# Three TensorE steps of a transformer kernel cut into four 32-column tiles each

## The chip, the cores and the metric

The kernel runs on one NeuronCore of a Trainium2 chip. The metric is the device time of one execution in microseconds (us). TensorE does the matrix products and writes them to PSUM (eight banks), VectorE, ScalarE and GpSimd work beside it, SyncE issues most DMAs. Engines run on their own queues and meet at semaphores.

## The reference, cut to what matters

Four layers run over x of shape (4, 1024, 128), each followed by a residual addition and a layer norm: a Mamba2 mixer with an MLP, a dense top-2 mixture of 8 experts, attention with 16 heads of 8 dimensions and a relative position bias, and a top-2 mixture of 8 experts with a capacity of 512 rows each. The change lies in what follows attention's softmax, in the third layer's output projection and in the fourth layer's routing:

```python
# third layer, after softmax(scores + bias) @ v, heads put side by side
return out @ w_out + b_out                      # (B*L, 128) @ (128, 128)
...
# fourth layer, routing
scores = jax.nn.softmax(xf @ w_gate, axis=-1)   # (B*L, 128) @ (128, 8): the logits
weights, idx = jax.lax.top_k(scores, TOP_K)
flat_e = idx.reshape(-1)
oh = jax.nn.one_hot(flat_e, N_EXP, dtype=jnp.int32)
pos = (jnp.cumsum(oh, axis=0) * oh).sum(-1) - 1 # place in the expert's queue: the rank sums
valid = pos < CAPACITY
```

## The kernel before

All of it is one program; each engine's instructions are written out in the order in which it runs them. The four sequences (batches, `B = 4`) pass through the first two layers, interleaved. Then comes the attention stage, a loop over 256 steps (`step`): per batch 8 halves (`n`: 4 groups of 4 heads, 2 halves of the queries) of 8 key tiles (`kt`) each.

A step has two parts, and in each part TensorE issues, in this order: `pv_burst` (the exponentials times v of two steps earlier: 4 float32 matmuls of 256 columns, one for each head), `weight_matmul` (scores transposed, keys on the partitions: 4 bfloat16 matmuls of 512 columns), on some steps one of the extra pieces below, `score_pair` (two groups of 4 bfloat16 matmuls, for the maxima), and another `weight_matmul`. All of these are in groups of four (`COL_GROUPS = 4`, `COLS = 32`): each matmul has 32 columns of weights and writes 32 partitions of PSUM, a quadrant of its own. VectorE reduces each `score_pair` to row maxima (L2033), ScalarE takes the exponentials of each `weight_matmul`'s result (L1400). TensorE waits for the reduction of two pairs earlier (`s_max`) and for the exponentials of two groups earlier (`p_ready`).

While batch b is in the attention stage, what follows attention for batch b-1 is done in between, by `after_attention` (L990), in the first part of a step, between `weight_matmul` and `score_pair`. For n = 0 the head outputs are transposed, for n = 1 and 2 (kt = 4) they are multiplied by the projection's weights (`heads_projected`, L970: one half of the tokens each, four matmuls of 128 x 128), for n = 3 the layer norm's result is transposed, for n = 4 the router's logits are taken (`route1`, L980, through `route`: 8 matmuls, one for each token tile, whose moving side is 8 columns wide), and for n = 6 the rank sums (`rank_sums`, L984: two bfloat16 matmuls with a triangle and with ones, over the 64 columns of the picks). These have the full 128 columns of weights, and so have the transposes (`transposes`, L581) and `keep_clock` (L596: matmuls whose result isn't used). One extra piece, the transpose of the row maxima's shift (`shift_transpose`, L921), has 32 columns.

VectorE takes up the results: `heads_added` (L2171, waits for `proj_out` and for `res_bias`, the bias that GpSimd adds), `route_logits` (waits for `route_psum`), `ranked` (L2175, waits for `rank_psum`). From the ranks GpSimd computes the row places and scatters the batch's rows to the experts' inputs, 16 indirect DMAs a batch (L1592), and then adds the bias for the next batch (L1576).

For the last batch, b = 3, no attention is left to work beside: `heads_turned`, `heads_projected`, `kept_turned`, `route1` and `rank_sums` follow one another after the loop (L1043 to L1052), each waiting for the engine before it. Then come the experts and the final sums.

Of the kernel before, what the change touches and what calls it, by code (L numbers as in the profile page):

```python
# [27 lines left out]
NT = L // P  # L28
HALF = L // 2
HT = NT // 2  # L30
# [8 lines left out]
E = 8  # L39
# [21 lines left out]
COLS = 32  # L61
COL_GROUPS = P // COLS
# [56 lines left out]
def build(nc, t):  # L119

    with ExitStack() as ctx:
        def sb(name, shape, dt=F32):
            return ctx.enter_context(nc.sbuf_tensor(name, shape, dt))
# [18 lines left out]
        ones16 = sb("ones16", [P, P], BF16)  # L142
        upto = sb("upto", [P, P])
        after = sb("after", [P, P])
        before16 = sb("before16", [P, P], BF16)
# [20 lines left out]
        w_route1 = sb("w_route1", [P, E])  # L166
# [6 lines left out]
        w_proj = sb("w_proj", [P, D])  # L173
# [57 lines left out]
        xnT = sb("xnT", [P, L])  # L231
# [135 lines left out]
        def bank(i):  # L367
            return ps[:, i, :]
# [8 lines left out]
        def own(H):  # L377
            return slice(H * HT, (H + 1) * HT)
# [201 lines left out]
        def _(pe):  # L580
# [6 lines left out]
            def tile(a, n):  # L587
                return a[:, n * P:(n + 1) * P]

            def mm(out, lhsT, rhs, first=True, last=True):  # L590
                return nc.tensor.matmul(out, lhsT, rhs, start=first, stop=last)  # L591

            def turned(kind, b):
                return 2 * TURN_NO[kind, b]

            def keep_clock(at, n):  # L596

                for _ in range(n):
                    mm(bank(at), ident16[:], ones16[:].unsqueeze(1).to_broadcast([P, HT, P]))
# [12 lines left out]
            def step_sizes(b):  # L612
                pe.wait_ge(S.in_T, 2 * b + 2)
                for i in range(NT):
                    last = mm(bank(TRB)[:, SSM_HEADS * i:SSM_HEADS * i + SSM_HEADS], tile(xinT, i),
                              w_in[:, 768:768 + SSM_HEADS])
                last.then_inc(S.dt_psum, 1)

            def decay_sums(b):
                pe.wait_ge(S.a_ready, b + 1)  # L620
                a32 = av[:].rearrange("p c h -> p (c h)")
                for i, m in enumerate((after, ones, upto)):
                    last = mm(bank(TRB)[:, 32 * i:32 * i + 32], m[:], a32)
                last.then_inc(S.cum_psum, 1)
# [148 lines left out]
            def route(to, w):  # L773

                for i in range(NT):
                    last = mm(bank(to)[:, E * i:E * i + E], tile(xnT, i), w[:])
                last.then_inc(S.route_psum, 1)
# [192 lines left out]
            def heads_projected(b, H, to):  # L970
                pe.wait_ge(S.oT_sb, 2 * b + H + 1)
                for i in range(HT):
                    last = mm(tile(bank(to), i), tile(xnT, H * HT + i), w_proj[:])
                last.then_inc(S.proj_out, 1)

            def kept_turned(b, H, to):
# [2 lines left out]

            def route1(b, to):  # L980
                pe.wait_ge(S.xnT_ready, turned("post", b) + 2)
                route(to, w_route1)

            def rank_sums(b, to):  # L984
                pe.wait_ge(S.pick16_ready, b + 1)
                m = pick16[:].rearrange("p t e -> p (t e)")
                mm(bank(to)[:, 0:NT * E], before16[:], m)
                mm(bank(to)[:, NT * E:2 * NT * E], ones16[:], m).then_inc(S.rank_psum, 1)

            def after_attention(b, n, kt):  # L990

                to = spare_bank(n)
                if n == 0 and kt in (4, 7):
                    tbank()
                    heads_turned(b, (kt - 4) // 3, to)
                if n in (1, 2) and kt == 4:
                    tbank()
                    heads_projected(b, n - 1, to)
                if n == 3 and kt in (4, 7):
                    tbank()  # L1000
                    kept_turned(b, (kt - 4) // 3, to)
                if n == 4 and kt == 4:
                    tbank()
                    route1(b, to)
                if n == 6 and kt == 4:
                    tbank()
                    rank_sums(b, to)
# [37 lines left out]
            for H in range(2):  # L1045
                heads_projected(B - 1, H, 2 + H)
            pe.wait_ge(S.oT_sb, 2 * B)
            keep_clock(5, 16)
            for H in range(2):
                kept_turned(B - 1, H, H)  # L1050
            route1(B - 1, 4)
            rank_sums(B - 1, 5)  # L1052


# [50 lines left out]
            for h in range(2 * B):  # L1105
                pe.wait_ge(res_loaded[h // 2], 16)
                for k in range(TOPK):
                    last = mm(bank(SUM_BANKS[h]), ident[:], res[:, h // 2, own(h % 2), k * D:(k + 1) * D], False, k == TOPK - 1)
# [1260 lines left out]
```

## Time and profile before

| | us |
|---|---|
| runs: median (lowest to highest) of 3 | 1447.23 (1445.83 to 1448.0) |
| the profiled execution, its own time | 1453.54 |
| span of the profiled execution, first to last instruction | 1451.8 |
| attention stage, about | 574 to 1307 |
| last batch's rest, up to the experts | 1307 to 1358 |

The page of the profile counts each engine's busy time. A float32 matmul leaves two records for TensorE (MATMUL), and as many weight loads (LDWEIGHTS, written PEld). A matmul's record runs from its start to the modelled end of its latency, so neighbouring records overlap; what a group costs is read from the distance between starts, or from the chain, where each piece has only the time that it adds. Most matmuls are issued by one helper (L591), so they are told apart by the names of their tiles: `space` are attention's, `w_proj,xnT` the projection's, `w_route,xnT` the logits', `pick,before` and `pick,ones` the rank sums'.

### The profile page before, as it was taken

Reading aid. Unit: us, or ns where it says so; the run is one execution under the profiler, and the core shown is the slowest. Engines: PE = TensorE matmul, PEld = TensorE weight load, DVE = VectorE, ACT = ScalarE, POOL = GpSimd, SP = SyncE. Lnnn points to the kernel's source line nnn. Section 1 sums busy time; section 2 is a strip of 40 time slices with the busy share of each in tenths; the row PEclk is TensorE's granted clock in tenths of the full one; section 3 lists DMA queues with packets and bytes.
Section 4 is the critical chain, followed back from the end, with each engine's and each line's share of the span. In section 5 each row is a group of like instructions: output and inputs, shape, how many; then the busy total and the mean of one; then the engine's idle time right before and its main releaser. Section 6 shows DMA issues by size and latency. Waiting matters only on the chain.

```text
span 1451.8 us, 36589 instructions
## 1 busy us (share of the span) xinstructions
PE 1312.1 (90%) x15136; PEld 708.1 (49%) x15136; DVE 1102.9 (76%) x2228; ACT 903.4 (62%) x1746; POOL 275.7 (19%) x409
## 2 busy tenths in 40 slices
PE   5998898899888978999999999999999999994886
PEld 2556455554544523555555454554545545432452
DVE  6776887779675788999988889989899898923113
ACT  5654355437422304888888788888888888881232
POOL 2212131130102013000000200601106011054462
PEclk9999999899899988999999999999999999996998
DMA  5080000200104703011110111202111000000235
GB/s 135 1 219 15 1 1 15 106 1 1 73 34 104 179 1 145 11 17 25 25 24 16 30 25 24 55 3 43 25 25 40 10 4 2 4 12 22 58 95 181
DMA packets 47431, 65.58 MB, mean 45 GB/s; under 512 B 9726, under 2 KB 34881, under 8 KB 45426
## 3 DMA queue, kind: packets, MB, share of 16 engines
q1 hardware_dynamic: 44194, 59.00, 15.7%
q0 software_dynamic: 3072, 4.25, 0.9%
q8 instruction: 120, 1.97, 0.6%
q14 instruction: 45, 0.37, 0.1%
HBM read 33.24 MB, written 32.03 MB: 45 GB/s over the span
## 4 chain that ended last, share of the span: by engine, by line
PE 53%; DVE 10%; issue 4%; POOL 2%; ACT 2%; DMA 2%; DVEq 0%; ACTq 0%; POOLq 0%
PE ps L591 38%; PE ps L955 12%; DVE smax L2033 5%; PE ps L584 2%; DVE x L1978 2%; POOL expert_in L1592 2%; DMA shift_rows<-shiftT 1%; ACT space L1400 1%; DMA space<-shift_rows 1%; DVE idx L1794 0%; DVE st L1742 0%; ACT space L1421 0%; DVE x_all L1760 0%; ACT xnT L1367 0%; ACT space L1442 0%
## 5 line engine op out<-in xcount | busy, mean ns | idle before, releaser
L591 PE MATMUL ps<-space 98*32 98x512 bf16 (+4 forms) x8704 | 647.0, 379 | 40.9 <-DVE space L1884 14.0
L1400 ACT ACTIVATE space<-ps 128x512 f32<-128x512 f32 x1024 | 604.4, 598 | 120.2 <-PE ps L591 73.3
L2033 DVE TENSOR_REDUCE smax<-ps 128x1 f32<-128x1024 f32 x512 | 615.1, 1222 | 71.9 <-PE ps L591 48.3
L591 PEld LDWEIGHTS ps<-space 98*32 98x32 bf16 (+4 forms) x8704 | 265.0, 99 | 332.6 <-issue 57.5
L955 PE MATMUL ps<-space 128*32 128x256 f32 x4096 | 316.3, 379 | 0.0
L955 PEld LDWEIGHTS ps<-space 128*32 128x32 f32 x4096 | 131.4, 111 | 91.7 <-issue 5.2
L1493 POOL TENSOR_SCALAR eps_sum<-mv 128x4 f32<-128x4 f32 x32 | 7.3, 229 | 592.0 <-DVEq L1749 591.6
L1258 ACT ACTIVATE btok<-ps 128x128 f32<-128x128 f32 x32 | 8.9, 277 | 129.3 <-issue 105.5
L591 PE MATMUL ps<-w_exp,xnT 128*128 128x512 f32 x128 | 69.6, 671 | 12.1 <-DVE x L1978 12.1
L1978 DVE SCALAR_TENSOR_TENSOR x<-ps,gsel,x 128x128 f32<-128x128 f32 x256 | 69.1, 342 | 10.1 <-PE ps L591 9.7
L591 PE MATMUL ps<-ones,ident 128*128 128x512 bf16 x228 | 58.7, 418 | 17.4 <-POOLq L1596 12.3
L1843 DVE SCALAR_TENSOR_TENSOR space<-space,conv_w 128x512 f32<-128x512 f32 x96 | 71.1, 750 | 2.3
L1592 POOL DMA_INDIRECT expert_in<-space,slot x64 | 62.9, 983 | 37.2 <-issue 19.3
L591 PE MATMUL ps<-space,w_in 128*128 128x512 f32 x96 | 57.1, 696 | 6.8 <-ACT space L1199 3.8
L2289 DVE TENSOR_TENSOR space<-space,ps 96x512 f32<-96x512 f32 x16 | 10.9, 684 | 67.0 <-ACT space L1429 67.0
L591 PEld LDWEIGHTS ps<-ones,ident 128*128 128x128 bf16 x228 | 23.8, 106 | 50.6 <-issue 18.4
L1522 POOL TENSOR_TENSOR space<-space,decay 128x256 f32<-128x256 f32 x28 | 17.1, 612 | 162.0 <-issue 115.5
L1873 DVE TENSOR_TENSOR space<-space,Gm 128x512 f32<-128x512 f32 x32 | 24.7, 773 | 26.4 <-ACT space L1264 26.4
L591 PEld LDWEIGHTS ps<-w_exp,xnT 128*128 128x128 f32 x128 | 24.3, 207 | 40.9 <-issue 23.7
L1495 POOL TENSOR_TENSOR rstd<-eps_sum,neg_half 128x4 f32<-128x4 f32 x40 | 41.6, 1039 | 3.3
L584 PE MATMUL ps<-ident,space 128*128 128x128 f32 x192 | 30.3, 289 | 12.1 <-DVE space L1810 11.4
L1275 ACT ACTIVATE aU<-upto,av 128x128 f32<-128x128 f32 x128 | 40.6, 396 | 0.0
(244 smaller groups left out, 1456.6 us busy)
## 6 DMA issues: line engine op xcount, KB each, us to landing
q_rows<-space SPq DMA_DIRECT2D x24, 256.0 KB, 2.4
k_rows<-space SPq DMA_DIRECT2D x24, 256.0 KB, 2.8
space<-k_rows SPq DMA_DIRECT2D x16, 384.0 KB, 5.3
space<-q_rows SPq DMA_DIRECT2D x16, 384.0 KB, 6.9
expert_out<-x_all SPq DMA_DIRECT2D x2, 2048.0 KB, 18.3
space<-expert_out SPq DMA_DIRECT2D x4, 1024.0 KB, 8.7
v_rows<-space SPq DMA_DIRECT2D x4, 668.0 KB, 3.6
space<-v_rows SPq DMA_DIRECT2D x4, 668.0 KB, 6.9
```

Of the source, the lines that this page charges most:

```text
L584: last = nc.tensor.transpose(tile(dst, i), src(i), ident[:])
L591: return nc.tensor.matmul(out, lhsT, rhs, start=first, stop=last)
L955: last = nc.tensor.matmul(bank(run_bank(N))[COLS * g:COLS * g + COLS, q0:q0 + PV_COLS], v_now[:, b % 2, kt, lo:lo + COLS], prob[:, QUAD * ...
L1275: last = nc.scalar.activation(aU[:, c % 2, h], upto[:], ACT.Copy, scale=av[:, c, h:h + 1])
L1400: nc.scalar.activation(prob[:, QUAD * (step % PROB_SETS) + unit % QUAD, :], bank(STB + unit % 2), ACT.Exp)\
L1495: g.tensor_tensor(out, eps_sum[:, 0:n], neg_half[:, 0:n], ALU.pow).then_inc(done, 1)
L1522: g.tensor_tensor(xw[:, c % 2], xdt[:, c % 2], decay[:, 0, c].unsqueeze(2).to_broadcast([P, SSM_HEADS, SSM_DIM]), ALU.mult).then_inc(S.xw_ ...
L1592: g.indirect_dma_start(expert_in, bass.IndirectOffsetOnAxis(ap=slot[:, k, i:i + 1], axis=0), xrow[:, i, k, :], None, bounds_check=E * CAPA ...
L1843: ins = v.scalar_tensor_tensor(out, raw[:, f, lo + k:lo + k + HALF], conv_w[:, f, k:k + 1], out, ALU.mult, ALU.add)
L1873: v.tensor_tensor(Wm[:, c % 2], EL[:, c % 2], Gm[:, c % 2].unsqueeze(1).to_broadcast([P, SSM_HEADS, P]), ALU.mult).then_inc(S.w_ready, 1)
L1978: ins = v.scalar_tensor_tensor(x2[:, i, :], tiles4(EXPERT_BANKS[k][w])[:, e, :], gsel[:, i, HT * (k % 2) + e:HT * (k % 2) + e + 1], x2[:, ...
L2033: v.tensor_reduce(smax[:, N % 2, i:i + 1], ps[:, b0:b0 + 2, :].rearrange("p k n -> p (k n)"), AX.X, ALU.max).then_inc(S.s_max, 1)
```

## The change

`heads_projected`, `route1` and `rank_sums` issue four matmuls in place of each one: matmul c takes columns 32c to 32c+31 of the stationary side and writes partitions 32c to 32c+31 of the same PSUM bank. The moving side, the banks, the waits and the increments stay, and the increment stays on the last matmul. `route0`, in the first layers, keeps `route`. The transposes and `keep_clock` stay as they are.

```diff
--- before.py
+++ after.py
@@ -586,6 +586,12 @@
 
             def tile(a, n):
                 return a[:, n * P:(n + 1) * P]
+
+            def quadrant(c):
+                return slice(COLS * c, COLS * c + COLS)
+
+            def columns(a, c):
+                return a[:, COLS * c:COLS * c + COLS]
 
             def mm(out, lhsT, rhs, first=True, last=True):
                 return nc.tensor.matmul(out, lhsT, rhs, start=first, stop=last)
@@ -970,7 +976,8 @@
             def heads_projected(b, H, to):
                 pe.wait_ge(S.oT_sb, 2 * b + H + 1)
                 for i in range(HT):
-                    last = mm(tile(bank(to), i), tile(xnT, H * HT + i), w_proj[:])
+                    for c in range(COL_GROUPS):
+                        last = mm(tile(bank(to), i)[quadrant(c)], columns(tile(xnT, H * HT + i), c), w_proj[:])
                 last.then_inc(S.proj_out, 1)
 
             def kept_turned(b, H, to):
@@ -979,13 +986,18 @@
 
             def route1(b, to):
                 pe.wait_ge(S.xnT_ready, turned("post", b) + 2)
-                route(to, w_route1)
+                for i in range(NT):
+                    for c in range(COL_GROUPS):
+                        last = mm(bank(to)[quadrant(c), E * i:E * i + E], columns(tile(xnT, i), c), w_route1[:])
+                last.then_inc(S.route_psum, 1)
 
             def rank_sums(b, to):
                 pe.wait_ge(S.pick16_ready, b + 1)
                 m = pick16[:].rearrange("p t e -> p (t e)")
-                mm(bank(to)[:, 0:NT * E], before16[:], m)
-                mm(bank(to)[:, NT * E:2 * NT * E], ones16[:], m).then_inc(S.rank_psum, 1)
+                for i, w in enumerate((before16, ones16)):
+                    for c in range(COL_GROUPS):
+                        last = mm(bank(to)[quadrant(c), NT * E * i:NT * E * (i + 1)], columns(w, c), m)
+                last.then_inc(S.rank_psum, 1)
 
             def after_attention(b, n, kt):
```

## Rows read from the trace of the kernel before

**Rows 1.** The page: two engines' busy time, and one group: busy, mean ns, idle.

```profile
PE 1312.1 (90%) x15136; PEld 708.1 (49%) x15136; DVE 1102.9 (76%) x2228; ACT 903.4 (62%) x1746; POOL 275.7 (19%) x409
...
L955 PEld LDWEIGHTS ps<-space 128*32 128x32 f32 x4096 | 131.4, 111 | 91.7 <-issue 5.2
```

**Rows 2.** Chain of waits, attention stage: start us, us, what.

```profile
783.74 2.07 PE ps L591 x24
785.80 0.43 PE ps L955 x8
786.24 0.87 PE ps L591 x16
...
855.72 2.86 PE ps L591 x32
...
902.69 1.15 PE ps L591 x18
```

**Rows 3.** Timeline around a projection: start us, us, instructions, [idle before <-releaser].

```profile
783.55 0.40 PE L591 MATMUL ps<-space 98*32 98x512 bf16 x4
...
783.88 1.16 PE L591 MATMUL ps<-w_proj,xnT 128*128 128x128 f32 x8
...
784.97 0.83 PE L591 MATMUL ps<-space 96*32 96x512 bf16 x12
...
785.64 2.53 DVE L2033 TENSOR_REDUCE smax<-ps 128x1 f32<-128x1024 f32 x2 [1.29 <-PE ps L591]
...
785.86 5.16 ACT L1400 ACTIVATE space<-ps 128x512 f32<-128x512 f32 x8 [1.26 <-PE ps L591]
```

**Rows 4.** Timeline after the logits (858 us) and around the rank sums (903 us).

```profile
858.41 2.53 DVE L2033 TENSOR_REDUCE smax<-ps 128x1 f32<-128x1024 f32 x2 [2.08 <-PE ps L591]
...
858.63 3.86 ACT L1400 ACTIVATE space<-ps 128x512 f32<-128x512 f32 x6 [2.06 <-PE ps L591]
...
902.84 0.10 PEld L591 LDWEIGHTS ps<-pick,before 128*128 128x128 bf16 x1 [0.43 <-issue]
...
903.89 4.51 ACT L1400 ACTIVATE space<-ps 128x512 f32<-128x512 f32 x7 [0.34 <-PE ps L591]
```

**Rows 5.** Chain of waits: the third batch's rank sums, and the last bias addition.

```profile
1276.54 1.15 PE ps L591 x18
...
1309.08 2.39 POOL x_all L1576
```

**Rows 6.** Timeline after the loop: VectorE's addition to the last batch's projection.

```profile
1311.59 0.69 DVE L2173 TENSOR_TENSOR x_all<-x_all,ps 128x512 f32<-128x512 f32 x1 [3.09 <-POOL x_all L1576]
```

**Rows 7.** Chain of waits, the last batch after the loop: logits and rank sums.

```profile
1319.87 3.31 PE ps L591 x16
...
1327.82 0.30 PE ps L591 x2
```

**Rows 8.** One tile's records, 855 to 858 us: ns min/median/max, first and last start.

```profile
L591 PE MATMUL ps<-w_route,xnT x16: 256/256/278, 855.9 to 857.6; 128*128 128x8 f32 x16
```

**Rows 9.** Chain of waits around a transpose of 32 columns (L925).

```profile
838.07 0.22 PE ps L591 x4
838.28 0.05 PE ps L925
838.33 0.65 PE ps L591 x12
```

**Rows 10.** Timeline: four weight loads of 32 columns, bfloat16 and float32.

```profile
779.40 0.10 PEld L591 LDWEIGHTS ps<-space 98*32 98x32 bf16 x4 [0.15 <-ACT space L1400]
...
1305.89 0.13 PEld L955 LDWEIGHTS ps<-space 128*32 128x32 f32 x4
```

**Rows 11.** Windows, the last batch's logits: stretch, its length, busy (instructions), PEclk, DMA.

```profile
1320.20:1323.20 3.00, 2.97 (x15) 2.87 (x14) 0.00 (x0) 1.50 (x2) 0.00 (x0) 0.50 0.01 3
```

**Rows 12.** Windows, a dense stretch of attention, same columns (PE, PEld, DVE, ACT, POOL).

```profile
799.93:801.93 2.00, 2.00 (x44) 1.04 (x44) 2.00 (x2) 1.88 (x5) 0.00 (x0) 1.00 0.94 148
```

## The prediction

> **What bounds the kernel now.** I read the busy shares first [rows 1]: TensorE is busy for 90% of the span, VectorE for 76%. That is a mean over stages, so next I took the chain that ended last through the attention stage, where most of the change sits. There it runs on TensorE almost without a break, and the reader should learn its rhythm: 16 matmuls of scores and weights in 0.87 us, four groups of four, so 0.217 for a group whose four tiles run side by side; then a burst of four float32 matmuls, eight records, in 0.43 [rows 2]. A step is twice 1.30, 2.6 us. VectorE's two reductions take 2.53 of it [rows 3]; it and ScalarE follow closely, but TensorE leads.
>
> The three steps of the change interrupt this rhythm. An output projection makes a piece of 24 records with 2.07 us, where the 16 alone take 0.87: it costs 2.07 - 0.87 = 1.20. The router's logits cost 2.86 - 0.87 = 1.99, the rank sums 1.15 - 0.87 = 0.28 [rows 2]. These prices repeat to 0.01 for each of the six projections, three logits and three rank sums inside the stage (three batches of four; the last batch is done after it). After each of them VectorE and ScalarE have stood idle for TensorE: 1.29 and 1.26 us at a projection [rows 3], 2.08 and 2.06 at the logits, 0.34 for ScalarE (and 0.37 for VectorE) at the rank sums [rows 4]. So here TensorE sets the time and the others have room to start earlier.
>
> The stage ends on another engine. The third batch's rank sums are on the chain at 1276.54; from there it goes over GpSimd's row scatters to GpSimd's bias addition at 1309.08 [rows 5], for which VectorE waits 3.09 us [rows 6]. All twelve places lie at or before 1276.54, so what they save moves this chain too. After it the last batch's logits stand on the chain with 3.31 us and its rank sums with 0.30 [rows 7].
>
> **The change, part by part.** No wait, semaphore or transfer is added or moved; a step's increment still hangs on its last matmul. A matmul with 128 columns of weights becomes four with 32, each into its own quadrant. A float32 matmul makes two records, each with its weight load: a projection goes from 8 to 32 matmul records, the logits from 16 to 64, the rank sums (bfloat16, one record each) from 2 to 8.
>
> First, what the old tiling loses. The last tiled group before a projection starts at 783.55 and needs 0.22; the projection starts at 783.88, so 0.11 is lost. The next tiled group starts at 784.97 [rows 3]. The logits' 16 records start from 855.9 to 857.6, one in 0.11 us [rows 8]. At that pace eight records make 0.89 of the projection's 1.20, which leaves 0.31 for going to full width, a first load that nothing covers, and coming back. For the logits 16 x 0.111 = 1.78 of 1.99 leave 0.21. Does a step in the 32-column tiling escape this? One row says so: the shift's transpose is 32 columns wide, sits in the same stream and costs 0.05, while the groups around it add up to 0.22 + 0.65 = 0.87 as ever [rows 9]. So I take the loss as gone.
>
> Projection: the burst shows four tiled float32 matmuls of 256 columns in 0.43 [rows 2]; with 128 columns that is 0.22, and four groups make 0.89. The streaming is as long as before and the loss alone is saved: 1.20 - 0.89 = 0.31, six times 1.86 us.
>
> Logits: each matmul streams 8 columns, so the weight load sets the pace, 0.111 for 128 float32 columns. A tile's 32 columns are a quarter, 0.028. What counts is whether four quadrants load side by side. Four float32 loads of 32 columns occupy 0.13 together, four bfloat16 ones 0.10 [rows 10], where one float32 load alone lasts 0.111 [rows 1]: they overlap almost wholly. Then two passes for each of eight token tiles are 16 waves of 0.028 + 0.004 = 0.51 us. The other end is one load after another, 64 x 0.028 = 1.78. I take 0.65: near the lower end because of rows 10, a quarter above it since 128 instructions in half a microsecond are denser than any stretch of the trace. Saved: 1.99 - 0.65 = 1.34, three times 4.0 us.
>
> Rank sums: two waves of four with 64 columns, each an eighth of 0.217, and two loads: 0.06 to 0.2; I take 0.10. Saved 0.18, three times 0.54. The Trainium skill speaks against this part: "TensorEngine Tiling (Array Packing)", section Tile-to-Partition Mapping, Restrictions, says that column tiling switches Fast Weight Load off. The row shows the full-width bfloat16 load at 0.10 us [rows 4] and four tiled ones at 0.10 together [rows 10], so the trace gives the rule no price here; by the rule the 0.54 would shrink towards nothing.
>
> Last batch: the projections end while VectorE still waits for GpSimd [rows 6], so they are worth nothing. The logits are on the chain, and the granted clock there is 0.50, the level of 1.2 GHz, from 1320.2 on [rows 11]. Before, 3.31. After: ten waves in the first 0.33 us at full clock, six of 0.064 at half, 0.38, and the latency of the last, some 0.35 (the rank sums, two short matmuls at this clock, take 0.30 in all [rows 7]): 1.1. Saved 2.2; if loads go one by one, 0. Rank sums: two loads and a latency before, eight and the same latency after; 0 to 0.06 lost, I take 0.
>
> Sum: 1.86 + 4.0 + 0.54 + 2.2 = 8.6 us. The profiled execution took 1453.54 us (span 1451.8, 1.7 around it); it would take 1444.9. It lies 6.3 above the median of 1447.23, from which I predict 1447.23 - 8.6 = 1438.6. Does something else come late? After each place VectorE and ScalarE keep idle time: 1.26 - 0.31, 2.06 - 1.34 and 0.34 - 0.18 are all above zero, so their later work shifts as much as TensorE's, and so do the later waits, which start from it.
>
> **Rivals.** (1) Loads one after another. For it: all weights come from one memory; against it: rows 10. Projections 1.86, logits 3 x 0.21 = 0.63, rank sums 0.3, last batch 0: 2.8 us, 1444.4.
>
> (2) A floor for each matmul, however few its columns. As a mechanism here: 60 columns are 60/512 of a group's 0.217, so 0.025 for each of the logits' 64 records, 1.6 us if the tiles share the floor. Logits 3 x 0.39 = 1.2, projections 1.86 (32 x 0.025 is below 0.89), rank sums 0.24, last batch 3.31 - 1.86 = 1.45: 4.75 us, 1442.5. The Trainium skill's "TensorEngine Tiling (Array Packing)", section Instruction Overhead, has such a rule: a matmul with one column takes as long as one with 60, and a dimension that is already small should not give the tiling factor. Against the mechanism: four loads of a group lie within 0.10 to 0.13 [rows 10], so the tiles start close together.
>
> (3) The other side: TensorE can't be fed. Loads and matmuls together, a projection goes from 16 instructions to 64, the logits from 32 to 128, the rank sums from 4 to 16. The densest two microseconds hold 88 [rows 12], 0.023 for each, though there the streaming sets the pace. If that were the limit of the feed, a projection would take 64 x 0.023 = 1.5, logits 2.9, rank sums 0.37: lost 6 x 0.3 + 3 x 0.95 + 3 x 0.09 = 4.9 us, the last batch near zero: 1452.1. It decides from 1.99 / 128 = 0.016 per instruction for the logits and 1.20 / 64 = 0.019 for a projection. For it: no row shows a faster feed that lasts; against it: in the steps' rhythm no group waits for one.
>
> (4) The saving comes back as waiting for VectorE, whose 2.53 per step [rows 3] is close to 2.6. Then only the last batch's 2.2 stays, 1445.0. Against it stand the idle times above.
>
> **How the numbers follow.** Forecast 52%, (1) 10%, (2) 15%, (3) 13%, (4) 10%. A measurement can tell about 0.2% here, 2.9 us, so faster means under 1444.3: the forecast, (2) and some of (1), 70%. Within 0.2%: (4) and the rest of (1), 17%. Slower: (3), 13%. The low end takes all records as free but for a projection's streaming: 1.86 + 3 x 1.99 + 3 x 0.28 + 3.0 = 11.7, so 1435.5. The high end leaves out (3) alone; it is no saving at all, at the highest of the runs of before: 1448.
>
> **What would show it.** In the chain after, a projection's piece should be near 0.87 + 0.89 = 1.76 us, the logits' 1.5, the rank sums' 1.0, with no gap before or behind, and the last batch's logits 1.1 instead of 3.31. Matmul records of the four quadrants should start within some 0.02 us of one another. Logits of 1.6 or more by themselves, in evenly spaced records, would mean (1) or (2). A projection over 1.2 with gaps between its records would mean (3). Pieces as short as forecast but longer waits for the reductions would mean (4).

## The result and the profile after

The changed kernel takes 1434.2 us (median of 6 runs, 1432.98 to 1438.61) beside 1448.07 for the kernel before on the same chip (1445.83 to 1452.13): a ratio of 0.9913, 95% interval 0.9889 to 0.9936, so 9.3 to 16.1 us were saved. Two more measurements of the changed kernel gave 0.9910 and 0.9927. The forecast was 1438.6 with a range from 1435.5: the direction and the mechanism were right, the saving was larger than the range allowed.

The profiled execution of after took 1432.98 us. Its page, to be held against [rows 1]: TensorE has 408 more matmul records (15544 - 15136) and is busy for 20 us less; VectorE's and ScalarE's work is the same as before.

```profile
span 1431.2 us, 37405 instructions
...
PE 1292.1 (90%) x15544; PEld 701.9 (49%) x15544; DVE 1102.3 (77%) x2228; ACT 903.3 (63%) x1746; POOL 275.7 (19%) x409
...
q8 instruction: 123, 2.02, 0.6%
```

The last line (a DMA queue: packets, MB, share) had 120 packets before; it comes back below.

The chain of waits of after (start us, us, what), at a projection, at the logits and at the rank sums, answers to [rows 2]. In the changed kernel the helper's line is L597 and the burst's L961.

```profile
774.81 0.43 PE ps L961 x8
775.24 1.75 PE ps L597 x48
776.99 0.43 PE ps L961 x8
...
845.96 1.42 PE ps L597 x61
...
891.49 0.93 PE ps L597 x24
```

Less the 0.87 of the 16 regular matmuls, a projection costs 1.75 - 0.87 = 0.88 (before 1.20), the logits 0.55 (before 1.99), the rank sums 0.06 (before 0.28). Each repeats within 0.01 at its other places. The timeline of after (start us, us, instructions, [idle before <-releaser]) shows the projection without a gap, where [rows 3] showed one on either side, and the logits:

```profile
775.06 0.40 PE L597 MATMUL ps<-space 98*32 98x512 bf16 x4
...
775.28 1.06 PE L597 MATMUL ps<-w_proj,xnT 128*32 128x128 f32 x32
...
776.15 0.83 PE L597 MATMUL ps<-space 96*32 96x512 bf16 x12
...
776.81 1.22 DVE L2045 TENSOR_REDUCE smax<-ps 128x1 f32<-128x1024 f32 x1 [0.96 <-PE ps L597]
...
845.99 0.69 PE L597 MATMUL ps<-w_route,xnT 128*32 128x8 f32 x62
...
847.20 2.53 DVE L2045 TENSOR_REDUCE smax<-ps 128x1 f32<-128x1024 f32 x2 [0.63 <-PE ps L597]
```

The tile's 64 records (min/median/max ns, first and last start) begin within 0.55 us, where 16 took 1.7 [rows 8]; that is 0.0086 us for a record, 0.034 for a wave of four:

```profile
L597 PE MATMUL ps<-w_route,xnT x64: 172/176/196, 846.0 to 846.5; 128*32 128x8 f32 x64
```

VectorE still waits for TensorE at both places (0.96 and 0.63 us against 1.29 and 2.08 in [rows 3, 4]), so no part of the saving came back there.

The last batch's logits, timeline of after, against [rows 7]:

```profile
1302.29 2.00 ACT L1385 ACTIVATE space<-x_all 128x1024 f32<-128x1024 f32 x2
...
1302.45 0.83 PE L597 MATMUL ps<-w_route,xnT 128*32 128x8 f32 x64 [0.69 <-ACT xnT L1379]
1303.32 0.23 DVE L1786 COPY lg<-ps 128x64 f32<-128x64 f32 x1 [2.27 <-PE ps L597]
...
1303.83 0.23 DVE L1791 TENSOR_TENSOR lg<-lg,red 128x64 f32<-128x64 f32 x1
1304.18 0.25 ACT L1257 ACTIVATE sc<-lg 128x64 f32<-128x64 f32 x1
```

The logits take 0.83 us instead of 3.31. Something new ends last: the exponentials at 1304.18 need VectorE's subtraction, done at 1304.06, and ScalarE, which copies rows (L1385) until 1304.29 by the records. In the chain of after these copies stand where the logits stood. By these records a still faster logits step would gain a tenth of a microsecond at most.

The two profiled executions differ by 20.6 us, which overstates the change: attention's first burst starts at 577.28 us before and at 570.05 after, and no changed instruction runs ahead of it. So I compare by stretches between marks. From the first burst to the start of VectorE's last instruction for the last batch's row places it took 754.93 us before and 742.40 after; from there to the end the two differ by less than 1 us.

### The profile page after: what moved, and what is told of

Its sections match the earlier page's. It is cut to its first block, busy times and chain, and to the rows that moved or that the text cites. A ratio compares the mean times of both kernels' runs of the same rounds, so it can differ in the third digit from the quotient of the medians.

```text
span 1431.2 us, 37405 instructions
## 1 busy us (share of the span) xinstructions
PE 1292.1 (90%) x15544; PEld 701.9 (49%) x15544; DVE 1102.3 (77%) x2228; ACT 903.3 (63%) x1746; POOL 275.7 (19%) x409
## 4 chain that ended last, share of the span: by engine, by line
PE 52%; DVE 10%; issue 4%; POOL 2%; ACT 2%; DMA 2%; DVEq 0%; ACTq 0%; POOLq 0%
PE ps L597 38%; PE ps L961 12%; DVE smax L2045 5%; PE ps L584 2%; DVE x L1990 2%; POOL expert_in L1604 2%; ACT space L1412 1%; DMA shift_rows<-shiftT 1%; DMA space<-shift_rows 1%; DVE st L1754 0%; DVE idx L1806 0%; ACT space L1433 0%; DVE x_all L1772 0%; ACT space L1454 0%; PE ps L1072 0%
## 5 line engine op out<-in xcount | busy, mean ns | idle before, releaser
L597 PE MATMUL ps<-space 98*32 98x512 bf16 (+4 forms) x8704 | 645.7, 379 | 38.5 <-DVE space L1896 14.4
L597 PEld LDWEIGHTS ps<-space 98*32 98x32 bf16 (+4 forms) x8704 | 267.8, 99 | 324.5 <-issue 55.8
L961 PE MATMUL ps<-space 128*32 128x256 f32 x4096 | 316.8, 379 | 0.0
L961 PEld LDWEIGHTS ps<-space 128*32 128x32 f32 x4096 | 133.1, 110 | 89.9 <-issue 5.0
L597 PE MATMUL ps<-w_exp,xnT 128*128 128x512 f32 x128 | 64.5, 628 | 12.3 <-DVE x L1990 12.3
L597 PE MATMUL ps<-ones,ident 128*128 128x512 bf16 x228 | 58.7, 417 | 17.5 <-POOLq L1608 12.3
L597 PE MATMUL ps<-space,w_in 128*128 128x512 f32 x96 | 54.1, 662 | 8.0 <-ACT space L1211 5.0
L597 PEld LDWEIGHTS ps<-ones,ident 128*128 128x128 bf16 x228 | 23.7, 106 | 50.7 <-issue 18.2
L597 PEld LDWEIGHTS ps<-w_exp,xnT 128*128 128x128 f32 x128 | 22.8, 194 | 39.5 <-issue 22.1
(244 smaller groups left out, 1438.3 us busy)
```

What stands on the lines that cost most here:

```text
L961: last = nc.tensor.matmul(bank(run_bank(N))[COLS * g:COLS * g + COLS, q0:q0 + PV_COLS], v_now[:, b % 2, kt, lo:lo + COLS], prob[:, QUAD * ...
```

## The experiments

Each kernel's net below is that stretch less the time in which TensorE waited for the shift's transfer or for nothing that the profile names, since these differ from execution to execution. "All" is the changed kernel, run again.

### The parts one by one

`a1_all` is the changed kernel, the other three keep one part of it: `a2_projection` the projections, `a3_logits` the logits, `a4_ranks` the rank sums, as in

```diff
-                    last = mm(tile(bank(to), i), tile(xnT, H * HT + i), w_proj[:])
+                    for c in range(COL_GROUPS):
+                        last = mm(tile(bank(to), i)[quadrant(c)], columns(tile(xnT, H * HT + i), c), w_proj[:])
```

> The changed kernel once more, all three steps tiled. Theory S (sites): the saving is what its own pieces of the chain lose, projections 6 x 0.32, logits 3 x 1.44, rank sums 3 x 0.22, the last batch's logits and what follows 2.37: 9.3 us, ratio 0.9936. Theory X (something more): the 13.9 us between the medians belong to the change, the 4.6 beyond the sites too: ratio 0.9904. Under S the start of the attention loop comes at a time that varies from execution to execution by several us with the granted clock before it; under X it comes earlier than in the kernel before each time.

> Only the output projection tiled, logits and rank sums as before. Theory S: 6 x 0.32 = 1.9 us saved, ratio 0.9987. Theory X, if the excess comes with any new code after the loop's start: 1.9 + 4.6 = 6.5, ratio 0.9955; if it comes with the projection's share, 2.9, 0.998.

> Only the router's logits tiled. Theory S: 3 x 1.44 + 2.37 = 6.7 us saved, ratio 0.9954. Theory X: 6.7 + 4.6 = 11.3, ratio 0.992; by share 10.0, 0.993.

> Only the rank sums tiled. Theory S: 3 x 0.22 = 0.66 us saved, ratio 0.9995, not to be told from 1. Theory X, if any new code brings the excess: 5.3, ratio 0.9963.

| | ratio to before, 95% | net stretch | less than before (750.6) |
|---|---|---|---|
| a1_all | 0.9910 (0.9877 to 0.9942) | 740.6 | 10.0 |
| a2_projection | 0.9973 (0.9945 to 1.0001) | 747.5 | 3.1 |
| a3_logits | 0.9938 (0.9917 to 0.9959) | 743.9 | 6.7 |
| a4_ranks | 0.9978 (0.9957 to 0.9999) | 750.6 | 0.0 |

750.6 is the mean of four profiles of the kernel before (750.5, 751.3, 750.7, and 749.8 with the padding of the last experiment); six of the changed kernel, three of them padded, give 740.8, 740.6, 740.3, 740.4, 741.0 and 741.5, a mean of 740.8. So the change itself is worth 9.8 us, and the parts' nets add up to that. Logits and last batch carry most of it. The ratios don't tell the theories apart: in all four runs the interval holds both forecasts. A single net is good to about one microsecond: the projections' 3.1 stands beside 6 x 0.32 = 1.9 at their places, the rank sums' 0.0 beside 3 x 0.22 = 0.7. The rank sums' saving does last: from the burst ahead of them to the burst twelve steps on it took 32.98, 32.65 and 28.63 us in the three batches of the kernel before and 32.77, 32.42 and 28.41 in `a4_ranks`.

### Work in place of the saved time

`b4_filled` is the changed kernel with tiled matmuls of about the saved length (result unused) ahead of each of the twelve places in the loop; the last batch stays fast.

```diff
+                if b < B - 1:
+                    filled(to, 512, 256)
                 for i in range(HT):
```

> The changed kernel with tiled matmuls of unused result put ahead of the twelve places in the loop (bank and tiling as the step's own), of about the length that the change saves there: 0.33 at a projection, 1.46 at the logits, 0.22 at the rank sums. The last batch stays as in the changed kernel. Theory S: only the last batch's 2.37 us are left of the saving, ratio 0.9984. Theory X: 2.4 + 4.6 = 7.0, ratio 0.9952.

The filling gives each place the length that it had before. Chain of `b4_filled` at a projection, the logits and the rank sums, against [rows 2]:

```profile
778.60 2.07 PE ps L597 x56
...
849.59 2.86 PE ps L597 x95
...
896.55 1.14 PE ps L597 x28
```

The ratio is 0.9997 (0.9977 to 1.0017), which leaves out theory X's 0.9952, and the net stretch is 748.0, 2.6 below 750.6: the last batch alone. So the saving lies in TensorE's time at these places and in the last batch, not in something else that the tiling touches. Theory X falls.

### What full width costs

Into the changed kernel, at one key tile of each half, ahead of its second group of matmuls: one unused bfloat16 matmul with 128 columns (`b1_full`) or the same as four of 32 (`b2_tiled`).

```diff
+                if u == 20:
+                    mm(bank(STB + unit % 2)[:, 0:P], ident16[:], ones16[:])
```

> The changed kernel with one more matmul in each of the 32 halves, at key tile 5: bfloat16, 128 columns of weights, 128 moving, its result overwritten by the group that follows. It measures going to full width and back by itself. If that is what cost 0.31 at a projection and 0.21 at the logits: 0.05 of streaming plus 0.15 to 0.3, so 6 to 11 us more than the changed kernel in all. If the width costs nothing by itself: 32 x 0.05 = 1.7 us.

> The same extra work as in b1_full at the same 32 places, as four matmuls with 32 columns each. By the projection's pieces a group of 128 moving bfloat16 columns adds 0.055: 1.8 us more than the changed kernel. If the number of instructions counts instead of the width, more than b1_full.

The chain at such a place, in `b1_full` and then in `b2_tiled`, where 16 matmuls alone take 0.87:

```profile
709.61 1.14 PE ps L597 x17
```

```profile
711.11 0.92 PE ps L597 x20
```

From the burst ahead to the burst behind, such a place takes 1.304 us in after, 1.586 in `b1_full` and 1.360 in `b2_tiled` (medians over the first 30 halves), so the full one costs 0.282 us and the tiled one 0.056. The same weights and columns: 0.226 us is the price of going to full width and back. In the timeline of `b1_full` the matmul stands apart, with the next group's first start 0.17 behind its own:

```profile
709.54 0.23 PE L597 MATMUL ps<-ones,ident 128*128 128x128 bf16 x1
...
709.71 0.83 PE L597 MATMUL ps<-space 98*32 98x512 bf16 x12
```

The totals hardly differ (ratios 0.9931 and 0.9934), and the net stretches are 743.6 and 742.6, against 740.8 of the changed kernel: 32 x 0.056 = 1.8 is what `b2_tiled` added, but of `b1_full`'s 32 x 0.282 = 9.0 only 2.8 arrived, and 6 to 11 had been expected. In halves where VectorE's reductions lead (n = 3 to 6) the 0.28 came off TensorE's next wait for VectorE: logits to rank sums is 45.52 us with the full matmuls in it and 45.53 without, in two batches of three (in the third a wait for the shift's transfer falls into it). A cost is a cost only where its engine ends last. At the twelve places of the change TensorE led: there VectorE and ScalarE had waited for it [rows 3, 4].

### The logits twice

`b3_twice` issues the logits' tiled matmuls twice.

```diff
-                for i in range(NT):
+                for i in 2 * tuple(range(NT)):
```

> The changed kernel with the 32 matmuls of the logits issued twice in succession (the second pass overwrites the first with the same numbers). It measures what sets their pace. In the changed kernel's trace the first 28 records start 0.008 us apart, four tiles side by side, the rest 0.0167 apart. Theory feed (instructions arrive at 0.0167 us for a load and its matmul once the queue has run dry): 64 x 0.0167 = 1.07 more in each of the three pieces in the loop, 1.42 becomes 2.5. Theory tiles (each quadrant's loads set the pace, the slower records being an end effect): 16 waves of 0.032 = 0.51 more, 1.42 becomes 1.95.

At the first and third places the 128 records run at the same pace as the 64: their starts lie within 1.08 us, against 0.55, and the third place's piece is 1.96 us where 1.95 was forecast. So the added 64 cost 0.53, 0.0083 each, as the tiles' pace says and not 1.07. (The 0.0167 behind that figure was my misreading: two interleaved records start in 0.0167.) But at the first place just behind the logits, and at the second among them, TensorE ran dry. Chain of `b3_twice`, and what the DMA queues moved from 844 to 848 us:

```profile
844.04 1.92 PE ps L597 x90
845.96 1.48 issue
847.44 0.39 PE ps L597 x2
```

```profile
DMA packets 1, 0.02 MB, mean 4 GB/s; under 512 B 0, under 2 KB 0, under 8 KB 0
...
q8 instruction: 1, 0.02, 2.1%
```

The one packet is 16 KB of instructions, which starts at 844.78. The next hole, 1.29 us, ends at 1035.64, and a packet of this kind starts at 1032.61: work goes on 2.7 and 3.0 us after a fetch starts. Where the fetch started 2.2 us ahead of the place (1217.26 for 1219.46), there was no hole. Queue 8 carries TensorE's code: in the trace of after there are 253 matmuls and weight loads (2 x 15544 / 123) to each of its packets. The Trainium skill, "Runtime: NRT & Kernel Launch", section Instruction fetch mechanics, says the same: blocks of 16 KiB or 256 instructions, which the sequencer fetches itself, and crossing a block is "mostly hidden". Here it isn't, at a place that uses 256 instructions in 1.1 us. So rival 3, TensorE can't be fed, is a true limit. The change stays under it, with 128 instructions at the logits, and its three traces show no such hole in the loop; three of the four of the kernel before have one of 0.3 to 0.6 us, which ends 2.3 to 2.4 us after a fetch starts. In all `b3_twice` took 0.9958 (0.9942 to 0.9974) of the kernel before.

### How far chance goes

`c_same` is the kernel before against itself, `c2_same` one more execution of it, `a5_all` the changed kernel again.

> The kernel before itself, under another name, as a measure of chance. Theory S: ratio 1 within its interval, but the start of the attention loop in its profile may differ from the first profile's 577.3 us by several us, because the granted clock before it differs. Theory X: the loop starts within 1 us of 577.3, since the program is the same.

> The kernel before once more, for its profile: the loop's start anywhere from 568 to 577 us, the stretch from there to the last batch's row places without the waits for the shift's transfer 751 us within 1.

> The changed kernel a third time. Without the waits for the shift's transfer, which vary from execution to execution, the stretch from the attention loop's start to the last batch's row places took 750.5 and 751.3 us in two profiles of the kernel before and 740.8 and 740.6 in two of the changed one, so 10.2 us belong to the change, ratio 0.993. Chance (start of the loop between 568 and 577 us whatever the kernel, and these waits) makes the rest. If the change also brings the loop forward, this profile's loop starts below 571 again and the ratio is 0.9905.

`c_same` gave 1.0001 (0.9978 to 1.0024); its first burst started at 568.00 us, 9.3 earlier than in the first profile of the same program, and at 568.14 in `c2_same`. So the kernel before can start its loop earlier than the changed one does (569.0 to 570.1 in three profiles), and theory X falls here too. The stretch after it took 753.99 and 752.61, against 742.16 in `a5_all` (0.9927, 0.9899 to 0.9955, which holds both of its forecasts; its loop began at 569.96). The first layers' granted clock differs by execution too: from 300 to 450 us it was 0.92 in the first profile of before, 0.93 and 0.94 in these two, 0.98 in after and 0.94 in `a1_all`, which is the same program as after. What makes the loop start early or late wasn't settled. Behind the row places one program differs as well: 119.6, 123.0 and 121.0 us in the three profiles of before, 118.7, 120.6 and 118.9 in the three of the changed kernel. There `c_same`, `c2_same` and `a1_all` show a further stretch of 3.4 to 6.8 us at a granted clock of 0.5 (in `c_same` from 1348.6 to 1355.4 us), which the other three don't have. Runs of the kernel before went from 1439.6 to 1457.0 us.

### The first layers' logits too

`c1_route0` also tiles `route`, which the first layers use.

```diff
-                    last = mm(bank(to)[:, E * i:E * i + E], tile(xnT, i), w[:])
+                    for c in range(COL_GROUPS):
+                        last = mm(bank(to)[quadrant(c), E * i:E * i + E], columns(tile(xnT, i), c), w[:])
```

> The changed kernel with the logits of the first layers' routing (4 places) tiled in the same way; their neighbours have full width, so each place goes into the tiling and out of it once. In the changed kernel VectorE waits 5.4 us in all for these logits. Theory: what limits a matmul of few columns is its weight load, wherever it stands, so 16 records of 0.11 (0.21 at half clock) become some 0.6 us plus 0.2 for the two switches: 1.0 to 1.3 us saved at each place, 4 to 5 us less than the changed kernel. Rival: the tiling pays only beside tiled work, and the switches and the cover by other engines leave nothing.

At the first of its places, timeline of `a1_all` and then of `c1_route0`:

```profile
137.02 1.85 PE L597 MATMUL ps<-w_route,xnT 128*128 128x8 f32 x16
...
138.91 0.23 DVE L1784 TENSOR_TENSOR lg<-ps,b_route 128x64 f32<-128x64 f32 x1 [1.65 <-PE ps L597]
```

```profile
138.93 0.72 PE L597 MATMUL ps<-w_route,xnT 128*32 128x8 f32 x64
...
139.71 0.23 DVE L1785 TENSOR_TENSOR lg<-ps,b_route 128x64 f32<-128x64 f32 x1 [0.82 <-PE ps L597]
```

From the matmuls to VectorE's addition it takes 0.78 us instead of 1.89, and VectorE's wait for the logits falls from 5.4 to 1.4 us over all places. In total nothing shows: 0.9931 (0.9908 to 0.9953), and the loop began late, at 574.30. The two executions differed before the first of these places already, so whether it pays stays open.

### Why some of the shift's transfers come late

In every half SyncE stores the row maxima's shift (L517), waits for it and loads it back (L520); TensorE waits for the load. From the store's issue to the load's it takes 1.39 us, but 1.7 to 3.7 at some halves (half 0, whose store lies ahead of the loop, isn't counted). In three profiles of before the store of half 26 (32 halves, from 0) was late by 1.7 to 2.1, and TensorE lost 1.2 to 1.5 us for it; in none of the three of the changed kernel. Three profiles of before waited 3.8, 2.4 and 1.5 us for these transfers in all, three of the changed kernel 1.6, 1.0 and 1.9. In the 14 traces so far 98 of 109 late stores (over 1.6 us) had a code fetch of TensorE that started between 0.6 us before and 1.1 after their issue. If that is the cause, the lateness sits where the fetches fall, and a padding of instructions far ahead of the loop moves it: `d1_pad64`, `d2_pad128` and `d3_pad192` are the changed kernel with 32, 64 and 96 small matmuls (two instructions each) in `route0` of the second batch, `d4_before_pad128` is the kernel before with 64.

```diff
+                if b == 1:
+                    for i in range(32):
+                        mm(bank(6)[COLS * (i % COL_GROUPS):COLS * (i % COL_GROUPS) + COLS, 0:E],
+                           ident16[:, 0:COLS], ones16[:, 0:E])
                 route(6, w_route0)
```

> The changed kernel, with 32 small bfloat16 matmuls (64 instructions of TensorE, result unused) in the first layers, long before the attention loop. Halves of the loop are numbered 0 to 31. Theory F: a store of the shift takes 1.39 us until its load is issued, but 1.7 to 3.3 where one of TensorE's 16 KB instruction fetches starts between 0.6 us before and 1.1 us after the store's issue; the 64 instructions move every fetch earlier by 64 instructions of work. Worked out from the fetches in the trace of the changed kernel: late stores at halves 4, 5, 6, 11, 12, 17, 26 (about 2.8), 29 and 30, none at 8, 9, 18, 21, 22, 27, 28; TensorE's waits for the shift 3.5 to 4.5 us instead of 1.0 to 1.9; the stretch from the loop's start to the last batch's places, net of these waits, 740.5 as before. Theory P, lateness belongs to the halves and to what the change did there: late at 8, 9, 18, 21, 22, 27, 28 as in the changed kernel, half 26 at 1.4, waits 1.0 to 1.9.

> The changed kernel with 64 small matmuls (128 instructions) in the first layers. Theory F: late stores at halves 1, 2, 3, 15 and 16 alone, none above about 2.6 us; waits for the shift 0.2 to 1.0 us, the least of all paddings worked out; stretch 740.5 to 741.5. Total 0 to 1.5 us below the changed kernel (1432.9 to 1434.7), too little to tell in a comparison. Theory P: late at 8, 9, 18, 21, 22, 27, 28, waits 1.0 to 1.9.

> The changed kernel with 96 small matmuls (192 instructions) in the first layers. Theory F: late stores at halves 19, 20 (or 14), 23 and 25, 2.3 to 2.5 us each; waits for the shift 0.5 to 1.0 us. Theory P: late at 8, 9, 18, 21, 22, 27, 28, waits 1.0 to 1.9.

> The kernel before with 64 small matmuls (128 instructions) in the first layers, nothing else. Theory F: the store at half 26, 3.1 to 3.5 us in all three profiles of before, takes 1.39; late ones at halves 1, 2, 3, 22 and 24 (or 21), at most 2.6; waits for the shift 0.3 to 0.8 us instead of 1.9 to 4.4; the stretch from the loop's start to the last batch's places 751 to 752, since its net of 750.5 to 751.3 stays. Theory P: 3.1 to 3.5 at half 26, late at 7 to 9, 17, 18, 27, 28, waits 1.9 to 4.4.

| | late stores (over 1.9 us) at halves | half 26, us | TensorE's waits, us |
|---|---|---|---|
| after | 8, 9, 18, 21, 22, 27, 28 | 1.39 | 1.6 |
| d1_pad64 | 4, 5, 6, 11, 12, 17, 26, 29, 30 | 2.47 | 4.4 |
| d2_pad128 | 1, 2, 13 to 17 | 1.39 | 4.1 |
| d3_pad192 | 10, 19, 20, 23, 24, 25 | 1.40 | 1.3 |
| c_same (before) | 7, 9, 17, 18, 26, 27, 28 | 3.09 | 2.4 |
| d4_before_pad128 | 1, 2, 3, 21, 22, 24, 29, 30 | 1.39 | 2.6 |

`d1_pad64` has the nine halves that were forecast and no other (7, 8 and 16 are at 1.8 to 1.9); of the seven that were late in after six are prompt, and 8 is at 1.8. In the other three the named halves came too (3 in `d2_pad128` with 1.8 us), with others that the forecast had just outside its window: 13, 14 and 17 in `d2_pad128`, 10 and 24 in `d3_pad192`, 29 and 30 in `d4_before_pad128`. Theory P, that lateness belongs to the halves, falls. In the four profiles 33 of the 35 stores with a fetch in that window took over 1.6 us, and 8 of the other 89. SyncE's timeline at half 26 and the DMA view of the time between the two issues show it, first in the kernel before (`c_same`):

```profile
1153.95 0.30 SPq L517 DMA_DIRECT2D shift_rows<-shiftT  x1
1157.05 0.59 SPq L520 DMA_DIRECT2D space<-shift_rows  x1
```

```profile
q8 instruction: 1, 0.02, 2.1%
q1 hardware_dynamic: 48, 0.01, 1.5%
```

Then in the same kernel with the padding (`d4_before_pad128`), the same two views:

```profile
1161.67 0.30 SPq L517 DMA_DIRECT2D shift_rows<-shiftT  x1
1163.07 0.59 SPq L520 DMA_DIRECT2D space<-shift_rows  x1
```

```profile
q1 hardware_dynamic: 48, 0.01, 2.7%
```

The 48 packets of the store are the same; one fetch beside them makes 1.4 us into 3.1. How it does so shows in `c_same` when that time is taken apart. From 1153.90 to 1154.95 us these packets start:

```profile
q8 instruction: 1, 0.02, 6.5%
q1 hardware_dynamic: 45, 0.01, 3.7%
```

From 1154.95 to 1155.98 none starts, and from 1155.98 on:

```profile
q1 hardware_dynamic: 3, 0.00, 0.8%
```

The store's last three packets start when the 16 KB packet, in the trace from 1154.92 to 1156.00, is done. So a fetch that starts later than the window I took can matter too. In all 18 traces five stores without one in that window took over 3 us, and in each of them a fetch starts 1.1 to 1.6 us after the issue, before the store's last packets (in `a5_all` two, in `a4_ranks`, `b4_filled` and `d2_pad128` one each).

My forecast of the waits, though, failed for `d2_pad128` (4.1 us where 0.2 to 1.0 was expected), `d4_before_pad128` (2.6 where 0.3 to 0.8 was expected) and, by less, `d3_pad192` (1.3 where 0.5 to 1.0 was expected): a fetch a few tenths of a microsecond earlier or later than worked out catches another half, and the padding can't be tuned that finely. `d2_pad128` takes 0.9929 (0.9910 to 0.9948); `d3_pad192`, with the fewest waits of the padded ones, took 1432.9 us in its one execution, no less than the changed kernel. So no version faster than the changed kernel was found.

## Why the prediction was right, and where it was wrong

**The bound.** Right. TensorE led at the twelve places, the work that the others had waiting started earlier, and GpSimd's bias addition at the end of the loop moved along: rank sums to bias addition took 32.3 us in after and 32.4 before. No wait of VectorE took the place of TensorE's (rival 4).

**Going to full width and back.** Right, and now shown by itself: 0.226 us (`b1_full`, `b2_tiled`). In the pieces it was read as 0.31 and 0.21. At a projection 0.32 came back; no run shows what the other 0.1 is.

**Projection.** 1.75 against 1.76 forecast for the piece. The distance between two projections of a batch, where no wait disturbs it, went from 23.51 to 23.19 us.

**Logits.** The four quadrants do load side by side, so rivals 1 and 2 fall with records 0.0086 us apart (rival 2 stood on 0.025). The moving side is 8 columns as before, and 32 columns of weights take 0.034 where 128 took 0.111: the pace follows the weights. The piece is 1.42 against 1.5: I had put a quarter on top of 16 waves for density, and the waves ran at 0.034 each with nothing on top. Term mis-sized: 0.65, measured 0.55, three times.

**Rank sums.** 0.93 against 1.0; the piece costs 0.06 in all, which leaves no room for slower loads. The Trainium skill's rule that column tiling switches Fast Weight Load off ("TensorEngine Tiling (Array Packing)", Restrictions), which spoke against this part, shows no price here.

**Last batch.** 0.83 against 1.1 for the logits. Logits to rank sums took 7.95, 8.23 and 8.24 us in three profiles of before, 5.57 and 5.58 in after and its repeats: 2.4 to 2.7 saved against 2.2, because more of it ran at the higher of the two clock levels (the granted clock over these matmuls was 0.75 in after and 0.90 in `a5_all`; my ten waves of 16 and a latency make it 0.66) and less latency came on top: the 64 records start within 0.63 us of the 0.83, which leaves 0.20 for it and not 0.35. ScalarE's row copies now end last there, which the prediction didn't name.

**The sum.** By places: projections 6 x 0.32 = 1.9, logits 3 x 1.44 = 4.3, rank sums 3 x 0.22 = 0.7, last batch 2.4 to 2.7, together 9.3 to 9.6 against 8.6 forecast; net stretches give 9.8.

**The step that failed.** "VectorE and ScalarE keep idle time ... so their later work shifts as much as TensorE's, and so do the later waits, which start from it." With this step the prediction put every change outside its own places at nothing. With the measured 9.8 alone the changed kernel would take 1448.07 - 9.8 = 1438.3, beside the forecast 1438.6; that they lie so close is luck in part, since the saving was 1.2 larger than the sum and the median of before 0.8 higher. The measured 1434.2 lies 4.1 below that. Part of it is shown: the waits don't shift. The change adds 816 instructions to TensorE, 3.2 blocks of code, and with them the fetches fall on other halves: half 26 lost its fetch. The waits for the shift, with the stalls that the profile doesn't name, went from 3.0 us (mean of 4.4, 2.7 and 1.9 in three profiles of before) to 1.5 (1.6, 1.0 and 1.9). These 1.5 us, a difference of single executions that differ among themselves by as much, are no virtue of the tiling: with 64 instructions more the same kernel waits 4.4, and the padded kernel before waits 2.6.

**The range.** Its low end, 1435.5, took the places alone, all records free, from a median of three runs. Places (9.8) and waits (1.5) give 11.3, inside its 11.7. The rest, up to the 12.6 of the ratio or the 13.9 of the medians, is within what the comparison itself leaves open (9.3 to 16.1), and no run shows a cause for it. By the profiles it may lie where the change runs no instruction of its own: ahead of the loop and behind the row places together, three of before took 689.1 to 696.9 us and three of the changed kernel 688.8 to 689.6, but with padding 688.3 to 693.5. So the low end left out the spread of the two medians, some 3 us to either side.

**TensorE can't be fed** (rival 3). Refuted for this change, yet real: 256 instructions in 1.1 us ran dry at two places of four. What the fetches have brought decides it, and not, as I had priced it, a pace per instruction.

## What to carry to other kernels

Where a stage's matmuls stand in 32-column tiles, give the odd step between them the same tiling, above all one whose moving side is short: there the weight load sets the pace, and four quadrants load side by side. Find the engine that ends last at that place first, since the same 0.28 us was lost in one half and free in another (`b1_full`). Make a forecast's range from the spread of the runs as well as from the terms, and expect an added instruction to move every later code fetch.

## What the runs showed of the hardware

- Full width between 32-column tiles and back: 0.226 us for a bfloat16 matmul of 128 moving columns (`b1_full`, `b2_tiled`).
- Float32 matmuls of 32 x 8 columns in four quadrants: one record in 0.0083 to 0.0086 us, where one of 128 x 8 takes 0.111 (`b3_twice`, after, before).
- TensorE's code comes in 16 KB packets among those of the data. A store of 8 KB beside which one starts takes 1.7 to 3.7 us instead of 1.39 (131 of 135 in 18 traces took over 1.6), its last packets coming behind the 16 KB one, which lasted 1.08 us in `c_same`. Of the 423 other stores with no such packet from 0.6 us before to 1.1 after their issue 19 took over 1.6 us. The five of them over 3 us had one up to 1.6 us after it; for the others the cause is open.
- 256 TensorE instructions in 1.1 us can empty what was fetched: holes of 1.3 to 1.5 us (`b3_twice`, at two places of four).
